# First sums of a graph network: gathers issued ahead into eight buffers, six per body between scatters, and no priming stores

## The chip, the cores and the metric

One core of a Trainium2 chip runs one launch of the kernel. The metric is device time in microseconds (us), the median over the runs shown. Engines are named TensorE (PE), VectorE (DVE), ScalarE (ACT), GpSimd (POOL) and SyncE (SP).

## The reference

```python
edge_index = jnp.stack([src, dst])                    # 25000 edges, dst sorted
h = jnp.maximum(_layernorm(x), 0.0)                   # x: 100000 nodes x 64, float32
x = x + _L0_gnn_ref(h, edge_index, W1, b1, W2, b2)    # agg = segment_sum(h[dst], src); MLP(agg + h)
h = jnp.maximum(_layernorm(x), 0.0)
x = x + _L1_gnn_ref(h, edge_index, edge_attr_32, ...) # five layers: MLP(x)[src] * MLP(edge), summed by dst, norm
return x
```

For every edge the first network takes the normed row of node dst and adds it to the sum of node src. src is in no order, so rows of x are gathered by one list and sums are scattered by another. The five layers behind it also need, for each edge and layer, a row made from the edge's attributes; these are made in the same stage as the first sums and stored as e_d.

## The kernel before

Four stages follow each other, each a block in which every engine has its own program: `setup_edges`, `first_sums`, `first_mlp` (the first network's MLP on all 98 tiles of nodes) and `layers`. The change lies in `first_sums` (lines 522 to 1208).

The edges are padded to 25 bodies of 1024, each eight tiles of 128 edges. Three things are done body by body, side by side:

- The sums. POOL gathers the rows of x by natd, one tile of 128 rows an instruction (L864, eight a body), into a slot of G. DVE norms them (L1055 to L1060) into H and signals act_in. DVE also compares the body's sources with each other (L1018, L1019), PE multiplies this pattern with H (L1160 to L1162), so that a source that stands twice in a pair of tiles is summed first; ACT copies the result to fs_sums (L917, summed). POOL scatters these sums into agg_d with addition in the DMA (L858, eight a body), at rows fs_addi that DVE makes (L1052, addrs).
- The edge rows of all five layers: PE and ACT (L1175 to L1186, L904, L911), stored by SP (L828).
- A search that places each source in the sorted list (L1197, L1198, L1077), and the statistics of four tiles of nodes (SP loads them, L823, DVE takes them, L1044).

The sums in agg_d are read and written by the transfer itself, so two scatters that may touch the same row must not be under way together. Two tiles of a pair are made free of that by the pattern; before the next pair POOL waits until both scatters have landed (`landed`, semaphores one_added). When all four pairs are in, POOL reports the body (L875, added). DVE waits for this report of two bodies back before it writes fs_addi (L1051), ACT before it writes fs_sums (L916); both tiles have two slots.

The programs are written by `staged(eng, count, *stages, turn=4)`: a list of steps, each with how many bodies it runs ahead; the middle of the bodies is a hardware loop of `turn` bodies, the first and last ones are written out. On POOL a gather step runs four bodies ahead, next_idx five: it copies the body's eight indices to a tile gi (L846) after waiting for act_in of four bodies earlier. The order in a body is: two scatters, two gathers, wait for the two scatters, four times. In front of the first scatter stand 32 gathers, and the wait for agg_zeroed.

agg_d is cleared by 16 stores of 1.5 MB that ACT issues (L890). SP's program begins with the lists; then it stores fs_junk to e_d once for each of the five layers and waits each time (L806, L807), so that the counters e_out stand at 16 when ACT first waits for them (L910); only then come the loads of each body, srcbc (L813) and ean (L816), the rows of nodes (L823) and the stores of edge rows (L828). Before its bodies DVE prepares weights for the layers (prepare_dve, L674).

E1 and E2 hold edge rows, G and the node rows XS lie in the large tile flags, which is used for its own purpose later.

Of the kernel before, what the change touches and what calls it, by code (L numbers as in the profile page):

```python
# [5 lines left out]
i32 = mybir.dt.int32  # L6
ALU = mybir.AluOpType
# [3 lines left out]
N = 100000  # L11
E = 25000
F = 64
# [7 lines left out]
P = 128  # L21
ET = 8
BE = ET * P
BODIES = -(-E // BE)
EP = BODIES * BE
GRP = BE // 2
# [6 lines left out]
NB = 8  # L33
# [23 lines left out]


CREDIT = 8


class Body:
# [71 lines left out]
def wait_apart(eng, passed, *waits):  # L134


    for semaphore, value in waits:
        eng.wait_ge(semaphore, value)
    eng.sem_inc(passed, 1)
# [382 lines left out]
def first_sums(nc, v):  # L522
# [12 lines left out]
    with semaphores(nc, "fs_") as sem, ExitStack() as ctx:  # L535
        def sb(name, shape, dt=fp32):
            return ctx.enter_context(nc.sbuf_tensor(name, shape, dt))
# [7 lines left out]
        eat = sb("eat", [P, 2, GRP])  # L545
        E1 = sb("fs_E1", [P, 4, GRP])
        E2 = sb("fs_E2", [P, L, GRP])
        at = v["ZEROS"] + PER * NB * F + BLK * NB * 6
        G = flags[:, at:at + 4 * ET * F].rearrange("p (w k f) -> p w k f", w=4, k=ET)
        H = sb("fs_H", [P, ET, F])  # L550
        eq = sb("fs_eq", [P, ET // 2, 3, P])
        junk = sb("fs_junk", [P, ET // 2, 3, P])
# [5 lines left out]
        rel = sb("fs_rel", [P, ET])  # L558
        away = sb("fs_away", [P, ET])
        addi = sb("fs_addi", [P, 2, ET], i32)  # L560
        gi = sb("fs_gi", [P, 4, ET], i32)
        t = norm_tiles(sb, ET, "fs")

        at = v["ZEROS"] + PER * NB * F
# [45 lines left out]
        xs_in = [sem(f"xs_in{q}") for q in range(PER)]  # L610
        ns_var, ns_log = sem("ns_var"), sem("ns_log")
        e_out = [sem(f"e_out{l}") for l in range(L)]
        gathered = [v["pool_sem"](f"gathered{w}") for w in range(4)]
        one_added = [v["pool_sem"](f"one_added{k}") for k in range(ET)]
        g_clear = sem("g_clear")
        E_SEMS = tuple(f"{k}{l}" for l in range(L) for k in ("e_up", "e1_", "e_down", "e2_"))
        body_sems = NORM_SEMS + ("sc_set", "eqs", "cnts", "oks", "firsts", "rels", "addrs", "act_in", "selected", "summed",
                                 "ea_turned", "eat_set", "copied", "added", "over", "sp_set", "seen0", "seen1") + E_SEMS + tuple(
                                     f"{k}{r}" for r in range(3) for k in ("search", "hits", "found", "counted"))
        s = {k: sem(k) for k in body_sems}  # L620
        passed, pe_passed = sem("pool_passed"), sem("pe_passed")
# [4 lines left out]
        U = sb("pr_U", [P, L, STEPS])  # L626
        gcen = sb("pr_gcen", [P, P])
        prod = sb("pr_prod", [F, STEPS * PAIRS])
        uz = sb("pr_uz", [F, NB * (NB + 1) * SROW])
        pr_turned, turned_set, short_mm, grown, grown_set = (sem(k) for k in ("pr_turned", "turned_set", "short_mm", "grown", "grown_set"))  # L630
        gi_set, last_mm, prod_set, prods_mm, uz_set, wrow_mm = (sem(k) for k in ("gi_set", "last_mm", "prod_set", "prods_mm", "uz_set", "wrow_mm"))
        scaled, prepared, pchain = sem("scaled"), sem("prepared"), sem("pchain")
# [157 lines left out]
        @block.sync  # L790
        def _(sp):
            for k in body_sems:
                sp.sem_inc(s[k], CREDIT)
            for h in (0, 1):
                lo, hi = h * EP // 2, (h + 1) * EP // 2
                for k, of, o in (("src", src_d, 1), ("cur", dst_d, 1), ("prv", dst_d, 0)):
                    sp.dma_start(raw[k][:, h, :], of[lo + o:hi + o].rearrange("(q j) -> q j", j=P)).then_inc(raw_in, 16)
            lo, hi = 2, EP // 2 + 2
            sp.dma_start(raw["nxt"][0:HT - 1, 0, :], dst_d[lo:hi - P].rearrange("(q j) -> q j", j=P)).then_inc(raw_in, 16)
            sp.dma_start(raw["nxt"][HT - 1:HT, 0, 0:P - 1], dst_d[hi - P:hi - 1].rearrange("(q j) -> q j", q=1)).then_inc(raw_in, 16)  # L800
            sp.dma_start(raw["nxt"][HT - 1:HT, 0, P - 1:P], dst_d[0:1].rearrange("(q j) -> q j", q=1)).then_inc(raw_in, 16)
            sp.dma_start(raw["nxt"][:, 1, :], dst_d[hi:hi + EP // 2].rearrange("(q j) -> q j", j=P)).then_inc(raw_in, 16)
            sp.wait_ge(lists, 1)
            sp.dma_start(flag_d.rearrange("(h q j) -> q h j", h=2, j=P), rowf["flag"][:]).then_inc(flags_out, 16)
            for l in range(L):
                sp.dma_start(e_d[l], junk[:].rearrange("p k m c -> p (k m c)")[:, 0:GRP]).then_inc(e_out[l], 16)  # L806
                sp.wait_ge(e_out[l], 16)  # L807
            sp.wait_ge(ea_copied, 32)

            def load(b):  # L810
                sp.wait_ge(s["eqs"], b.older)
                sp.wait_ge(s["over"], b.older)
                sp.dma_start(srcbc[:, b.u, :], src_d[bass.ds(b.i * BE + 1, BE)].rearrange("(o e) -> o e", o=1).to_broadcast([P, BE])).then_inc(src_in[b.u], 16)  # L813
                sp.wait_ge(s["ea_turned"], b.older)
                for a, lo in ((0, b.i * GRP), (1, EP - GRP - b.i * GRP)):
                    sp.dma_start(ean[:, b.u].rearrange("p (k a) f -> p a k f", a=2)[:, a],  # L816
                                 ea_d[bass.ds(lo, GRP), :].rearrange("(k p) f -> p k f", p=P)).then_inc(ea_in[b.u], 16)

            def load_rows(b):
                for h in (0, 1):  # L820
                    sp.wait_ge(s[f"seen{h}"], b.prev)
                    for q, tile, n in node_tiles(b, h):
                        sp.dma_start(XS[0:n, q], x[bass.ds(tile * BN, n * NB), :].rearrange("(p g) f -> p g f", g=NB)).then_inc(xs_in[q], 16)  # L823

            def store_e(b):
                for l in range(L):
                    sp.wait_ge(s[f"e2_{l}"], b.now)
                    sp.dma_start(e_d[bass.ds(b.i + l * BODIES, 1)].rearrange("o p c -> (o p) c"), E2[:, l, :]).then_inc(e_out[l], 16)  # L828

            staged(sp, BODIES, (1, load), (0, load_rows), (0, store_e))  # L830
            sp.wait_ge(flags_out, 16)
            sp.wait_ge(agg_zeroed, 16 * CLEARS)
            for l in range(L):
                sp.wait_ge(e_out[l], 16 * (BODIES + 1))

        @block.gpsimd
        def _(pool):
            nc.gpsimd.iota(places[:], pattern=[[2 * ET, P]], base=2 * ET, channel_multiplier=0,
                           allow_small_or_imprecise_dtypes=True).then_inc(places_set, 1)
            pool.wait_ge(lists, 1)  # L840
            pool.wait_ge(g_clear, 1)

            def next_idx(b):

                pool.wait_ge(s["act_in"], b.oldest)
                nc.gpsimd.tensor_copy(gi[:, b.w, :], natd[:, bass.ds(b.i * ET, ET)]).then_inc(s["copied"], 1)  # L846

            def ready(b):
                wait_apart(pool, passed, (s["act_in"], b.oldest), (s["copied"], b.now))

            def ready_to_add(b):

                pool.wait_ge(agg_zeroed, 16 * CLEARS)
                wait_apart(pool, passed, (s["addrs"], b.now), (s["summed"], b.now))

            def add_one(k):
                def step(b):
                    pool.indirect_dma_start(out=agg_d, out_offset=bass.IndirectOffsetOnAxis(ap=addi[:, b.u, k:k + 1], axis=0),  # L858
                                            in_=sums[:, b.u, k, :], in_offset=None, compute_op=ALU.add).then_inc(one_added[k], 16)
                return step  # L860

            def gather_one(k):
                def step(b):
                    pool.indirect_dma_start(out=G[:, b.w, k, :], out_offset=None, in_=x,  # L864
                                            in_offset=bass.IndirectOffsetOnAxis(ap=gi[:, b.w, k:k + 1], axis=0),
                                            bounds_check=N - 1, oob_is_err=False).then_inc(gathered[b.w], 16)
                return step

            def landed(k):
                def step(b):  # L870
                    wait_apart(pool, passed, (one_added[k], b.value("adds", (b.i + 1) * 16)))
                return step

            def all_added(b):
                pool.sem_inc(s["added"], 1)  # L875

            steps = [(4, ready), (0, ready_to_add)]
            for k in range(0, ET, 2):  # L880
                steps += [(0, add_one(k)), (0, add_one(k + 1)), (4, gather_one(k)), (4, gather_one(k + 1)), (0, landed(k)), (0, landed(k + 1))]
            staged(pool, BODIES, *steps, (0, all_added), (5, next_idx))

        @block.scalar
        def _(act):
# [43 lines left out]
        def _(dve):  # L929
# [119 lines left out]
            def front_add(b):  # L1049
# [1 line left out]
                dve.wait_ge(s["added"], b.older)  # L1051
                nc.vector.tensor_tensor(addi[:, b.u, :], rel[:], spare[:], ALU.add).then_inc(s["addrs"], 1)  # L1052

                dve.wait_ge(gathered[b.w], b.in4(8))
                norm_stats(nc, dve, t, s, b, G[:, b.w], 0, ET).then_inc(s["stats"], 1)  # L1055
                norm_moments(nc, dve, t, s, b, ET)
                nc.vector.scalar_tensor_tensor(t["ctr"][:], over(t["tw"][:], F), -0.5, G[:, b.w], ALU.mult, ALU.add).then_inc(s["centred"], 1)
                dve.wait_ge(s["centred"], b.now)
                dve.wait_ge(s["rstd"], b.now)
                nc.vector.scalar_tensor_tensor(H[:], t["ctr"][:], 0.0, over(t["rs"][:], F), ALU.max, ALU.mult).then_inc(s["act_in"], 1)  # L1060
# [21 lines left out]
                return step  # L1082

            dve.wait_ge(places_set, 1)
            staged(dve, BODIES, (1, front), (0, node_stats(0)), (1, front_add), (0, find(0)), (0, find(1)), (0, node_stats(1)), (0, find(2)), (1, passed_tiles))
            dve.wait_ge(s["found2"], BODIES + CREDIT)
            for r in range(3):
                dve.wait_ge(s[f"counted{r}"], BODIES + CREDIT)
# [962 lines left out]
```

## Time and profile before

| | us |
|---|---|
| median of 3 runs | 3712.14 |
| lowest, highest run | 3709.14, 3714.44 |
| the profiled execution, its own time | 3720.06 |
| its span in the profile | 3718.3 |
| first gather, first scatter, last report of a body in it | 57.73, 137.70, 844.8 |

The profile is that of one execution. Busy times are read by stretch; the waits give, for each instruction line, what ended the idle time before it; the timeline lists instructions with their start, their duration and, in brackets, the idle time of the engine before them and what ended it. "issue" is idle time in which the engine waited for nothing that the profile shows. A wait for several things is put down to the one that came last by the profile.

### The profile page before, as it was taken

The numbers are of one execution on the slowest core, as the hardware profiler recorded it, in microseconds if no ns is written. First come the engines' busy times: TensorE is split into PE (matmuls) and PEld (weight loads), VectorE is DVE, ScalarE is ACT, GpSimd is POOL, SyncE is SP. The second block draws the span as 40 slices with busy tenths as digits, with TensorE's granted clock in tenths as the row PEclk, the third lists the DMA queues.
The fourth block names the chain that finished last, engine by engine and source line by source line (L and its number), as shares of the span: only waits on it lengthen the run. The fifth ranks groups of instructions, "written<-read, shape, count | busy, mean of one in ns | idle before, by whom it ended". The sixth has DMA issues, their size and how long they took to land.

```text
span 3718.3 us, 56392 instructions
## 1 busy us (share of the span) xinstructions
PE 2457.9 (66%) x11786; PEld 1312.0 (35%) x11786; DVE 2471.9 (66%) x9881; ACT 2004.3 (54%) x5224; POOL 2062.5 (55%) x2017
## 2 busy tenths in 40 slices
PE   3776777666998366667587775787757775444433
PEld 2433344332443133333244442444434443111111
DVE  3656666665777378878599995989869996322322
ACT  0222222224666388888477884877758785222222
POOL 3477777750000777776255543555355552777776
PEclk9988888878999578888799997999879997555555
DMA  7644454436775233333333332333233332111210
GB/s 285 194 122 116 120 138 120 118 82 200 253 255 197 82 115 117 128 120 113 105 103 121 115 101 89 111 113 121 84 99 121 121 112 98 60 57 59 64 54 22
DMA packets 285728, 446.50 MB, mean 120 GB/s; under 512 B 111955, under 2 KB 122551, under 8 KB 283444
## 3 DMA queue, kind: packets, MB, share of 16 engines
q1 hardware_dynamic: 191480, 374.78, 30.4%
q0 software_dynamic: 80000, 36.56, 6.4%
q10 hardware_dynamic: 14096, 33.75, 2.4%
q14 instruction: 133, 1.09, 0.1%
q8 instruction: 19, 0.31, 0.0%
HBM read 267.98 MB, written 202.86 MB: 127 GB/s over the span
## 4 chain that ended last, share of the span: by engine, by line
DVE 21%; PE 15%; ACT 13%; issue 10%; POOL 4%; DMA 3%; DVEq 0%; POOLq 0%; ACTq 0%; SPq 0%
DVE ly_WT L1964 6%; ACT ly_NS L1787 4%; ACT ly_NS L1779 3%; PE banks L1631 3%; DVE ly_t_st L1918 3%; POOL ly_X L1562 2%; POOL ly_ST L1575 2%; DVE ly_tn_st L1946 2%; PE banks L1706 2%; DMA ly_ST<-st_d,ly_gi 2%; PE bank L1661 2%; DVE ly_WT L1982 2%; ACT ly_ST L1766 1%; PE banks L1638 1%; PE banks L1612 1%
## 5 line engine op out<-in xcount | busy, mean ns | idle before, releaser
L1575 POOL DMA_INDIRECT ly_ST<-st_d,ly_gi x800 | 864.5, 1081 | 586.4 <-issue 306.4
L1562 POOL DMA_INDIRECT ly_X<-x_d,ly_gi x400 | 413.6, 1034 | 127.7 <-issue 127.4
L858 POOL DMA_INDIRECT agg_d<-fs_sums,fs_addi x200 | 330.8, 1654 | 148.6 <-issue 70.1
L1964 DVE TENSOR_REDUCE ly_WT<-ly_SQ 125x10 f32<-125x640 f32 x400 | 325.0, 812 | 119.7 <-ACT ly_SQ L1808 118.6
L1631 PE MATMUL banks<-ly_XT,wcur 64*128 64x512 f32 x500 | 184.0, 821 | 223.1 <-ACT ly_XDT L1744 223.1
L1684 PE MATMUL banks<-rhs,ly_TT 64*125 64x320 f32 x1600 | 329.9, 516 | 0.0
L1612 PE MATMUL banks<-ident,ly_ST 128*128 128x128 f32 x500 | 104.1, 346 | 296.7 <-DMA ly_ST<-st_d,ly_gi 272.5
L1918 DVE BATCH_NORM_STATS2 ly_t_st<-bank 128x6 f32<-128x64 f32 x1000 | 143.1, 215 | 223.2 <-PE bank L1661 223.1
L1808 ACT ACTIVATE ly_SQ<-banks 125x640 f32<-125x640 f32 x400 | 276.8, 693 | 22.9 <-PE banks L1684 19.8
L864 POOL DMA_INDIRECT flags<-in_x_dram,fs_gi x200 | 214.4, 1072 | 69.2 <-issue 50.2
L1779 ACT ACTIVATE ly_NS<-bank,ly_t_nb,ly_t_rs 128x64 f32<-128x64 f32 x800 | 248.7, 443 | 0.0
L1787 ACT ACTIVATE ly_NS<-bank,ly_t_nb,ly_t_rs 128x64 f32<-128x64 f32 x800 | 245.9, 406 | 0.0
L1586 POOL DMA_INDIRECT out_dram<-ly_XD,ly_li x200 | 198.3, 991 | 72.4 <-issue 65.0
L1887 DVE SCALAR_TENSOR_TENSOR ly_MSG<-banks,wcur,ly_E 128x512 f32<-128x512 f32 x125 | 93.8, 750 | 182.6 <-PE banks L1640 182.5
L1555 POOL COPY ly_gi<-srci 128x8 int32 (+1 forms) x25 | 6.0, 241 | 361.0 <-SPq L1494 360.9
L1183 PE MATMUL bank<-eat,wall 64*128 64x512 f32 x150 | 106.9, 799 | 147.1 <-ACT fs_E L911 147.1
L1638 PE MATMUL banks<-ly_XT,wcur 128*128 128x512 f32 x250 | 173.7, 783 | 41.0 <-ACT ly_HB L1749 33.8
L1684 PEld LDWEIGHTS banks<-rhs,ly_TT 64*125 64x125 f32 x1600 | 157.3, 211 | 123.0 <-issue 104.5
L1739 ACT ACTIVATE ly_XT<-banks,wcur 128x512 f32<-128x512 f32 x25 | 19.5, 778 | 330.3 <-PE banks L1612 307.5
L1612 PEld LDWEIGHTS banks<-ident,ly_ST 128*128 128x128 f32 x500 | 78.4, 181 | 337.3 <-DMA ly_ST<-st_d,ly_gi 310.9
L1749 ACT ACTIVATE ly_HB<-banks,wcur 128x1024 f32<-128x1024 f32 x125 | 139.3, 1114 | 86.8 <-PE banks L1631 86.8
L1704 PE MATMUL banks<-wrow,ly_SST 48*125 48x512 f32 x200 | 122.8, 696 | 83.4 <-ACT ly_SST L1831 83.4
(348 smaller groups left out, 6487.0 us busy)
## 6 DMA issues: line engine op xcount, KB each, us to landing
ly_ST<-st_d SPq DMA_DIRECT2D x100, 512.0 KB, 5.7
st_d<-ly_NS SPq DMA_DIRECT2D x77, 512.0 KB, 6.2
e_d<-fs_E SPq DMA_DIRECT2D x125, 256.0 KB
ly_E<-e_d SPq DMA_DIRECT2D x125, 256.0 KB, 8.1
st_d<-ly_NS SPq DMA_DIRECT2D x25, 1024.0 KB, 7.3
out_dram<-ly_ON SPq DMA_DIRECT2D x102, 250.0 KB
agg_d<-flags ACTq DMA_DIRECT2D x16, 1566.5 KB, 30.3
ly_XN<-x_d SPq DMA_DIRECT2D x100, 250.0 KB
```

The costliest lines, as they stand in the source:

```text
L858: pool.indirect_dma_start(out=agg_d, out_offset=bass.IndirectOffsetOnAxis(ap=addi[:, b.u, k:k + 1], axis=0), in_=sums[:, b.u, k, :], in_of ...
L864: pool.indirect_dma_start(out=G[:, b.w, k, :], out_offset=None, in_=x, in_offset=bass.IndirectOffsetOnAxis(ap=gi[:, b.w, k:k + 1], axis=0) ...
L1562: pool.indirect_dma_start(out=X1[:, b.w, k, :], out_offset=None, in_=x1_d, in_offset=bass.IndirectOffsetOnAxis(ap=gi[:, b.w, k:k + 1], axi ...
L1575: pool.indirect_dma_start(out=ST[:, b.w, k, :], out_offset=None, in_=st_rows, in_offset=bass.IndirectOffsetOnAxis(ap=gi[:, b.w, k:k + 1], ...
L1612: last = nc.tensor.transpose(IN[:, k * P:(k + 1) * P], ST[:, b.w, 2 * k:2 * k + 2, :].rearrange("p a f -> p (a f)"), ident[:])
L1631: last = nc.tensor.matmul(PS2[:, a * GRP:(a + 1) * GRP], wcur[a * F:(a + 1) * F, W1_C:W1_C + HID], XT[a * F:(a + 1) * F, b.u, :], start=Tr ...
L1684: last = nc.tensor.matmul(NODES[q % 2][0:CP, a * GRP:a * GRP + LEAD], TT[a * F:(a + 1) * F, b.w, q * CP:(q + 1) * CP], rhs[a * F:(a + 1) * ...
L1779: last = nc.scalar.activation(NS[:, b.u, ET + g, :], BACK_DST[:, g * F:(g + 1) * F], ACT.Identity, bias=t1["nb"][:, g:g + 1], scale=t1["rs ...
L1787: last = nc.scalar.activation(NS[:, b.u, g, :], BACK_SRC[:, g * F:(g + 1) * F], ACT.Identity, bias=t1["nb"][:, ET + g:ET + g + 1], scale=t ...
L1808: nc.scalar.activation(SQ[:, q % 2], NODES[q % 2][0:CP, :].rearrange("p (a c) -> p a c", a=2)[:, :, 0:LEAD], ACT.Square).then_inc(sn[f"sq{ ...
L1918: last = nc.vector.bn_stats(t1["st"][:, g, :], BACK_DST[:, g * F:(g + 1) * F])
L1964: nc.vector.tensor_reduce(WT[:, b.u, 2 * q:2 * q + 2, :, 0], SQ[:, q % 2].rearrange("p a (l f) -> p a l f", f=F), AX.X, ALU.add).then_inc( ...
```

## The change

Priming: SP no longer stores fs_junk to e_d; it adds 16 to each counter e_out instead. Gathers: G becomes a tile of its own with eight slots (AHEAD), the indices are read from natd itself, so the tile gi, its copies and the semaphore copied go. POOL's program is written out for all 25 bodies. It issues 64 gathers, then waits for agg_zeroed, then adds body by body; between two scatters and the wait for them stand one or two gathers, six a body (RATE), so the last body with gathers is body 22, with four. A slot is written again when H of eight bodies back is done. DVE's loop is turned over eight bodies and takes G by b.x. The tile uz of the preparation moves into flags.

```diff
+AHEAD = 8
+RATE = 6
...
-        at = v["ZEROS"] + PER * NB * F + BLK * NB * 6
-        G = flags[:, at:at + 4 * ET * F].rearrange("p (w k f) -> p w k f", w=4, k=ET)
+        G = sb("fs_G", [P, AHEAD, ET, F])
...
-        gi = sb("fs_gi", [P, 4, ET], i32)
...
-        gathered = [v["pool_sem"](f"gathered{w}") for w in range(4)]
+        gathered = [v["pool_sem"](f"gathered{x}") for x in range(AHEAD)]
...
-        uz = sb("pr_uz", [F, NB * (NB + 1) * SROW])
+        at = v["ZEROS"] + PER * NB * F + BLK * NB * 6
+        uz = flags[0:F, at:at + NB * (NB + 1) * SROW]
...
             for l in range(L):
-                sp.dma_start(e_d[l], junk[:].rearrange("p k m c -> p (k m c)")[:, 0:GRP]).then_inc(e_out[l], 16)
-                sp.wait_ge(e_out[l], 16)
+                sp.sem_inc(e_out[l], 16)
...
-            steps = [(4, ready), (0, ready_to_add)]
-            for k in range(0, ET, 2):
-                steps += [(0, add_one(k)), (0, add_one(k + 1)), (4, gather_one(k)), (4, gather_one(k + 1)), (0, landed(k)), (0, landed(k + 1))]
-            staged(pool, BODIES, *steps, (0, all_added), (5, next_idx))
+            def add_two(i, k):
+                for h in (k, k + 1):
+                    pool.indirect_dma_start(out=agg_d, out_offset=bass.IndirectOffsetOnAxis(ap=addi[:, i % 2, h:h + 1], axis=0),
+                                            in_=sums[:, i % 2, h, :], in_offset=None, compute_op=ALU.add).then_inc(one_added[h], 16)
+
+            def landed(i, k):
+                wait_apart(pool, passed, (one_added[k], 16 * (i + 1)), (one_added[k + 1], 16 * (i + 1)))
+
+            def gather(lo, hi):
+
+                for tile in range(lo, min(hi, TILES)):
+                    i, k = divmod(tile, ET)
+                    if k == 0 and i >= AHEAD:
+                        wait_apart(pool, passed, (s["act_in"], i - AHEAD + 1 + CREDIT))
+                    pool.indirect_dma_start(out=G[:, i % AHEAD, k, :], out_offset=None, in_=x,
+                                            in_offset=bass.IndirectOffsetOnAxis(ap=natd[:, tile:tile + 1], axis=0),
+                                            bounds_check=N - 1, oob_is_err=False).then_inc(gathered[i % AHEAD], 16)
+
+            gather(0, AHEAD * ET)
+            pool.wait_ge(agg_zeroed, 16 * CLEARS)
+            for i in range(BODIES):
+                wait_apart(pool, passed, (s["addrs"], i + 1 + CREDIT), (s["summed"], i + 1 + CREDIT))
+                for k in range(0, ET, 2):
+                    add_two(i, k)
+                    at = AHEAD * ET + RATE * i
+                    gather(at + RATE * k // ET, at + RATE * (k + 2) // ET)
+                    landed(i, k)
+                pool.sem_inc(s["added"], 1)
...
-                dve.wait_ge(gathered[b.w], b.in4(8))
+                dve.wait_ge(gathered[b.x], b.in8(8))
...
-            staged(dve, BODIES, (1, front), (0, node_stats(0)), (1, front_add), (0, find(0)), (0, find(1)), (0, node_stats(1)), (0, find(2)), (1, passed_tiles))
+            staged(dve, BODIES, (1, front), (0, node_stats(0)), (1, front_add), (0, find(0)), (0, find(1)), (0, node_stats(1)), (0, find(2)), (1, passed_tiles), turn=8)
```

## Rows read from the trace of the kernel before

**Rows 1.** The page of the profile: span, busy time, the group of the gathers.

```profile
span 3718.3 us, 56392 instructions
...
PE 2457.9 (66%) x11786; PEld 1312.0 (35%) x11786; DVE 2471.9 (66%) x9881; ACT 2004.3 (54%) x5224; POOL 2062.5 (55%) x2017
...
L864 POOL DMA_INDIRECT flags<-in_x_dram,fs_gi x200 | 214.4, 1072 | 69.2 <-issue 50.2
```

**Rows 2.** Busy time by stretch: us, then each engine's busy us, clock, DMA share, GB/s.

```profile
102.00:137.00 35.00, 20.33 (x118) 9.96 (x118) 10.20 (x53) 8.22 (x14) 0.93 (x2) 1.00 0.57 202
```

**Rows 3.** The waits, 160 to 741 us: who waited for whom, us in total, times, longest.

```profile
DVE fs_addi L1052 <- POOLq L875: 107.1, 20, 8.9
...
POOL agg_d L858 <- issue: 60.8, 142, 2.1
...
POOL agg_d L858 <- DMA agg_d<-fs_sums,fs_addi: 26.7, 20, 2.0
...
DVE fs_sc L1012 <- issue: 10.9, 5, 2.6
```

**Rows 4.** Timeline of POOL before the first scatter: start, us, what [idle before <-releaser].

```profile
57.73 1.21 POOL L864 DMA_INDIRECT flags<-in_x_dram,fs_gi  x1 [6.70 <-issue]
...
101.21 1.00 POOL L864 DMA_INDIRECT flags<-in_x_dram,fs_gi  x1 [0.30 <-issue]
...
125.32 0.71 POOL L846 COPY fs_gi<-natd 128x8 int32<-128x8 int32 x1 [23.11 <-DVE fs_H L1060]
...
137.70 1.79 POOL L858 DMA_INDIRECT agg_d<-fs_sums,fs_addi  x1 [11.66 <-ACT fs_sums L917]
```

**Rows 5.** Timeline of SP's queue, before the first body.

```profile
51.10 49.22 SPq L806 DMA_DIRECT2D e_d<-fs_junk  x5
...
109.69 0.34 SPq L813 DMA_DIRECT2D srcbc<-src_d  x1
```

**Rows 6.** Timeline of DVE, start of body 0.

```profile
113.76 0.28 DVE L1018 TENSOR_SCALAR fs_eq<-srcbc,fs_sc 128x128 f32<-128x128 int32 x1 [14.20 <-issue]
```

**Rows 7.** Timeline of POOL, two marks of the body at 627.82 us.

```profile
642.57 1.74 POOL L858 DMA_INDIRECT agg_d<-fs_sums,fs_addi  x1 [1.43 <-DMA agg_d<-fs_sums,fs_addi]
...
656.86 1.95 POOL L858 DMA_INDIRECT agg_d<-fs_sums,fs_addi  x1 [1.03 <-issue]
```

**Rows 8.** The copies of gi: duration min/median/max in ns, first and last start.

```profile
L846 POOL COPY fs_gi<-natd x25: 187/194/715, 50.8 to 713.4; 128x8 int32 x20, 128x8 int32<-128x8 int32 x5
```

**Rows 9.** Timeline of POOL, pairs of body 21, starts of bodies 22 to 24.

```profile
742.38 1.63 POOL L858 DMA_INDIRECT agg_d<-fs_sums,fs_addi  x1 [0.30 <-issue]
...
748.27 1.57 POOL L858 DMA_INDIRECT agg_d<-fs_sums,fs_addi  x1 [2.29 <-DMA agg_d<-fs_sums,fs_addi]
...
755.64 1.74 POOL L858 DMA_INDIRECT agg_d<-fs_sums,fs_addi  x1 [3.93 <-DMA agg_d<-fs_sums,fs_addi]
...
762.35 1.55 POOL L858 DMA_INDIRECT agg_d<-fs_sums,fs_addi  x1 [3.01 <-DMA agg_d<-fs_sums,fs_addi]
...
769.32 1.55 POOL L858 DMA_INDIRECT agg_d<-fs_sums,fs_addi  x1 [3.56 <-DVE fs_addi L1052]
...
796.34 1.55 POOL L858 DMA_INDIRECT agg_d<-fs_sums,fs_addi  x1 [3.95 <-DVE fs_addi L1052]
...
820.25 3.27 POOL L858 DMA_INDIRECT agg_d<-fs_sums,fs_addi  x1 [2.59 <-issue]
```

**Rows 10.** The clears' line: issues and time to landing.

```profile
L890 ACTq DMA_DIRECT2D agg_d<-flags x16: 356/1284/4073, 40.1 to 65.3; - x16
...
DMA to landing us min/median/max: 5.2/30.3/46.0
```

**Rows 11.** DMA queues, 57 to 80 us: packets, MB, share of 16 engines.

```profile
q1 hardware_dynamic: 440, 0.58, 7.0%
q0 software_dynamic: 382, 0.40, 4.9%
```

**Rows 12.** POOL's reports that a body is added: first and last.

```profile
L875 POOLq EVENT_SEMAPHORE  x25: 17/17/17, 164.4 to 844.8; - x25
```

More of the change, by code:

```diff
@@ L617, in first_sums @@
         body_sems = NORM_SEMS + ("sc_set", "eqs", "cnts", "oks", "firsts", "rels", "addrs", "act_in", "selected", "summed",
-                                 "ea_turned", "eat_set", "copied", "added", "over", "sp_set", "seen0", "seen1") + E_SEMS + tuple(
+                                 "ea_turned", "eat_set", "added", "over", "sp_set", "seen0", "seen1") + E_SEMS + tuple(
                                      f"{k}{r}" for r in range(3) for k in ("search", "hits", "found", "counted"))
@@ L841, in _ @@
             pool.wait_ge(g_clear, 1)
[L843 to L874, printed above, removed]
+            def add_two(i, k):
+                for h in (k, k + 1):
+                    pool.indirect_dma_start(out=agg_d, out_offset=bass.IndirectOffsetOnAxis(ap=addi[:, i % 2, h:h + 1], axis=0),
+                                            in_=sums[:, i % 2, h, :], in_offset=None, compute_op=ALU.add).then_inc(one_added[h], 16)
@@ L1052, in front_add @@
                 nc.vector.tensor_tensor(addi[:, b.u, :], rel[:], spare[:], ALU.add).then_inc(s["addrs"], 1)
-                dve.wait_ge(gathered[b.w], b.in4(8))
-                norm_stats(nc, dve, t, s, b, G[:, b.w], 0, ET).then_inc(s["stats"], 1)
+                dve.wait_ge(gathered[b.x], b.in8(8))
+                norm_stats(nc, dve, t, s, b, G[:, b.x], 0, ET).then_inc(s["stats"], 1)
                 norm_moments(nc, dve, t, s, b, ET)
-                nc.vector.scalar_tensor_tensor(t["ctr"][:], over(t["tw"][:], F), -0.5, G[:, b.w], ALU.mult, ALU.add).then_inc(s["centred"], 1)
+                nc.vector.scalar_tensor_tensor(t["ctr"][:], over(t["tw"][:], F), -0.5, G[:, b.x], ALU.mult, ALU.add).then_inc(s["centred"], 1)
                 dve.wait_ge(s["centred"], b.now)
```

## The prediction

> **What bounds the kernel now.** I read the page first: no engine is busy for more than about two thirds of the span [rows 1], so the bound has to be found stage by stage. The busy times by stretch show the hole to look for: from 102 to 137 us POOL, which issues the gathers and scatters of the first sums, is busy for 0.93 of 35 us [rows 2]. The waits of the stage behind it say who sets the pace [rows 3]: from 160 to 741 us, 20 bodies, DVE waits 107.1 us, 5.4 us a body, for POOL's report that the scatters of a body are done. POOL's scatters wait only for issue and for POOL's own transfers. Nobody holds POOL up, so its pace is the stage's.
>
> The start has another bound, to be read in the order of time. POOL issues 32 gathers from 57.73 to 102.2 us, then waits 23.11 us for H of body 0 and 11.66 us for its sums, and the first scatter stands at 137.70 [rows 4]. SP had been storing five priming tiles, one waiting for the other, and its first load of srcbc leaves only at 109.69 us [rows 5]. DVE stood idle for 14.20 us before it compares from 113.76 [rows 6], so it was ready at 99.6. From 113.76 to the first scatter it is 23.9 us.
>
> From then on 21 bodies have gathers, 137.70 to 742.38 us, **28.79 us** each; the other engines would need 28.8 - 5.4 = 23.4. In a body, two scatters are followed by two gathers, and the next two scatters wait until the first two have landed. The marks of one body [rows 7] show both kinds of cover: at 642.57 the gathers were done and 1.43 us more went by until the landing; at 656.86 the gathers, the copy of gi (0.19 us [rows 8]) and 1.03 us of issue covered the landing entirely. The last four bodies have no gathers and show the pauses bare [rows 9]: in body 21 they are 2.29, 3.93, 3.01 and 3.56 us after the four pairs, and body 21 lasts 26.94, body 22 27.02, body 23 23.91 us. Eight gathers at 1.07 us and 0.3 of issue each are 11 us of POOL's time, and yet they cost the body only 28.8 - 27.0 = 1.8 us; the rest fills pauses.
>
> **The body after the change.** It has six gathers, after the four pairs in the pattern 1, 2, 1, 2. One takes 0.30 + 1.0 + 0.30 = 1.6 us, less than the bare pauses in its two places, 2.29 and 3.01. Two take 2.9 us, less than those in theirs, 3.93 and 3.56. All six are hidden in a pause like these, so I take the bare **27.0 us** for every body with gathers. The copies of gi (0.2 us, and 0.7 us more issue than elsewhere), the jumps of POOL's loop and its register work are gone in the bare bodies too; nothing is added for them. Bounds: not below 24.3, which is body 23 (few loads beside it), with 0.4 for a short pause that two gathers would stretch; not above 27.9, today's body less the copy's 0.9. I choose 27.0 because bodies 21 and 22 do the same scatters beside nearly the same loads and stores.
>
> A rule of the Trainium skill speaks against counting a removed gather as won time (DMA: Bandwidth & Descriptors, Anatomy of one DMA): a DMA issued from GpSimd has a fixed cost of about 2.0 us, mostly the receipt of the write. By it a pair's pause cannot shrink with what stands in it, and the sum is the one below, 33 us. Without it, each gather counts in full, which is rival 4, 60 us. The trace agrees with the rule: no bare pause in [rows 9] is under 2.29 us.
>
> **The start after the change.** 64 gathers are issued instead of 32. In a row they come every 1.31 us (1.0 busy, 0.30 idle, the row at 101.21 in [rows 4]), so they end at 57.7 + 64 x 1.31 = 141.6 and the first scatter starts at about **142.0**: 4.3 us later than now, for 32 gathers put into idle time. Two other things must be there by then, and are. Body 0: without the priming stores SP's loads leave at about 51 us. Beside the clears they are slow; but DVE can't begin before 99.6, and 23.9 us from there is 123.5. Loads that landed only at 110 would still give 134. The clears: the last is issued at 65.3 us and the longest took 46.0 to land [rows 10], so they end by 111; the loads now beside them may cost some us. From 57 to 80 us SP's queue had 7.0% of the engines' time, POOL's 4.9% [rows 11], and the rest was the clears. The larger clearing of the gather buffers (twice the columns, DVE) lies where POOL waits for the lists; uncovered it would cost under 2 us.
>
> **The other edits.** DVE's loop covers eight bodies instead of four, three turns instead of six. What DVE loses or wins there is hidden by its wait for POOL, 27.0 - 23.4 = 3.6 us a body. Gathers now wait for H of eight bodies back, seven bodies old when asked. The last gather of body 23 is issued while body 21 is added, and DVE asks for it when body 21 is reported: near, but the report waits for later scatters. uz in the flags tile and three more semaphores to clear: nothing.
>
> **The sum.** First scatter 142.0; bodies 0 to 22 at 27.0 make 621.0; body 23 as now 23.9; body 24 as now, 820.25 to the last report at 844.8 [rows 9, 12], 24.6. Last report at 811.5 instead of 844.8: **33.3 us** less. As terms: 21 x 1.79 = 37.6 won, 4.3 lost. All behind it starts earlier and is the same code. The profiled execution took 3720.06 us (span 3718.3), 7.9 above the median of the three runs, 3712.14; it becomes 3686.8, and the median **3679**.
>
> **The rivals.**
> 1. The forecast: POOL stays the bound and the pauses hold the gathers. Body 26.2 to 27.7, gain 17 to 52 us, 3660 to 3695. For it: bodies 21 and 22. Chance 0.77.
> 2. The long pauses shrink. They are long where loads and stores cross a landing; if these fall elsewhere, as engines and POOL drift apart, a body nears body 23: at 25 us the gain is 33 + 23 x 2 = 79, at 26 it is 56. Against: DVE still starts each body on POOL's report, so the transfers keep their places. Chance 0.08, about 3645.
> 3. The pauses grow: loads that were hidden under two gathers show after one. Body 28.0, gain 33 - 23 = 10 us, 3702. For it: 1.43 us of open landing at 642.57. Against: body 21's one-gather pauses. Chance 0.05.
> 4. Gathers count in full: 21 bodies win 2 x 1.4 + 0.9 = 3.7 us, 78 in all; bodies 21 and 22 get ten gathers, 14 us; 4 lost at the start. Gain 60, 3652. The bare bodies speak against it. Chance 0.03.
> 5. Slower: **DVE becomes the bound.** Its loop body doubles, and each of the five jumps in the stretch showed 2.2 us of idle time, 10.9 in all [rows 3]. If code of that length stalled DVE throughout, its 23.4 us would have to grow past (844.8 - 142.0)/25 = 28.1 to undo the gain, and past 28.4 to be slower by over 0.2%. At 30 us the stage ends at 892, 47 us later: 3759. Half as many jumps speak against it. Chance 0.03.
> 6. POOL can't run ahead: the second 32 gathers stall while the clears fill the engines, or the clears land after 142. First scatter at 155: 3692; at 180: 3717. Against: POOL's queue moved 0.40 MB from 57 to 80 us [rows 11], and 16 gathers of 32 KB (128 rows of 64 numbers), 0.52 MB, were issued then; it kept nearly up. Chance 0.04.
>
> **The numbers.** 0.2% is 7.4 us, about what a measurement of this kernel can tell from no change. Faster by more than that: rivals 1, 2 and 4 and most of 3 and 6, 0.94. Slower: most of 5, 0.03. Between: 0.03. The range is that of the forecast, with a us added above for cases 3 and 6, which it holds in part; outside are 2, 4, 5 and their rest, 0.2.
>
> **What the changed profile would show.** Right: SP's first load of srcbc at about 51 us; 64 gathers in a row to 142 and the first scatter within 1 us of them; bodies of 27 us; POOL waiting for its own transfers by about 0.7 to 1.4 us after the one-gather pairs, and never for ACT or DVE; DVE still waiting for POOL, 3 to 4 us a body; the last report at 811. Wrong in the start, if POOL waits behind its 64th gather; wrong in the body, if the mean of bodies 0 to 22 leaves 26.2 to 27.7; wrong in the bound, if scatters wait for fs_addi or fs_sums.

## The result and the profile after

The changed kernel takes **3732.40 us** (median of 5 runs, 3728.80 to 3733.41), the one before on the same chip 3712.14 (5 runs, 3709.14 to 3714.48): a ratio of 1.0052 [1.0037, 1.0067]. It is slower by 20 us. The forecast was 3679, in a range of 3660 to 3696: wrong in its sign. The profiled execution took 3732.52 us, next to its median; that of before lay 7.9 above its own.

The page of the changed kernel, to be held against [rows 1], and the row of its q14, the DMA queue that the profile names "instruction" (133 packets, 1.09 MB in all before):

```profile
span 3730.9 us, 56126 instructions
...
PE 2471.4 (66%) x11786; PEld 1314.2 (35%) x11786; DVE 2467.3 (66%) x9881; ACT 2004.5 (54%) x5224; POOL 2053.7 (55%) x1992
...
q14 instruction: 191, 1.56, 0.1%
...
L857 POOL DMA_INDIRECT fs_G<-in_x_dram,natd x200 | 211.6, 1058 | 80.9 <-issue 57.7
```

The busy times are those of before within 14 us. So I went through the stages in the order of time, with the marks of the forecast.

**The start.** Timeline of the kernel after: POOL's first and last gather before the scatters, the first scatter, then SP's first load of srcbc, then DVE's first compare:

```profile
52.40 1.21 POOL L857 DMA_INDIRECT fs_G<-in_x_dram,natd  x1 [20.17 <-DVE rowf_flag L950]
...
136.28 1.00 POOL L857 DMA_INDIRECT fs_G<-in_x_dram,natd  x1 [0.30 <-issue]
137.59 1.62 POOL L845 DMA_INDIRECT agg_d<-fs_sums,fs_addi  x1 [0.30 <-issue]
```

```profile
52.20 0.92 SPq L813 DMA_DIRECT2D srcbc<-src_d  x1
```

```profile
100.04 0.28 DVE L1006 TENSOR_SCALAR fs_eq<-srcbc,fs_sc 128x128 f32<-128x128 int32 x1
```

All 64 gathers run in a row and the first scatter follows at once, as forecast, at 137.59 us where 142.0 was said: the first gather stands at 52.40, and was expected where it stood before, at 57.73 [rows 4]. The stretch of 102 to 142 us, against [rows 2]:

```profile
102.00:142.00 40.00, 34.03 (x178) 16.69 (x179) 22.75 (x127) 15.41 (x27) 31.15 (x30) 1.00 0.64 204
```

POOL, busy for 0.93 of 35 us before, is busy for 31.15 of 40.

**The bodies.** The waits of the kernel after, 165 to 736 us, to be held against [rows 3], and POOL's reports, against [rows 12]:

```profile
DVE fs_addi L1040 <- POOLq L870: 86.6, 21, 6.2
...
POOL agg_d L845 <- issue: 81.4, 138, 3.8
...
POOL agg_d L845 <- DMA agg_d<-fs_sums,fs_addi: 30.3, 20, 2.4
...
POOL agg_d L845 <- DVE fs_addi L1040: 7.3, 10, 1.0
```

```profile
L870 POOLq EVENT_SEMAPHORE  x25: 17/17/17, 164.0 to 811.9; - x25
```

POOL still sets the pace: DVE waits for it for 4.1 us a body (86.6 / 21). The first scatter of body 23:

```profile
763.58 1.54 POOL L845 DMA_INDIRECT agg_d<-fs_sums,fs_addi  x1 [3.36 <-DVE fs_addi L1040]
```

So a body takes (763.58 - 137.59) / 23 = 27.2 us; 27.0 was forecast. The last report comes at **811.9**, forecast 811.5, 844.8 before. Up to here the kernel is 32.9 us ahead.

**The layers.** Here the lead goes. ACT's ly_XDT stands once in each body of each layer. Its rows, queried in windows of one layer each, show the first and the last start (layers 0 to 4), first of the kernel before:

```profile
L1744 ACT ACTIVATE ly_XDT<-banks,wcur x25: 761/761/769, 1264.8 to 1790.1; 128x512 f32<-128x512 f32 x25
L1744 ACT ACTIVATE ly_XDT<-banks,wcur x25: 761/761/777, 1845.5 to 2231.3; 128x512 f32<-128x512 f32 x25
L1744 ACT ACTIVATE ly_XDT<-banks,wcur x25: 761/761/779, 2286.7 to 2674.1; 128x512 f32<-128x512 f32 x25
L1744 ACT ACTIVATE ly_XDT<-banks,wcur x25: 761/761/777, 2728.6 to 3114.2; 128x512 f32<-128x512 f32 x25
L1744 ACT ACTIVATE ly_XDT<-banks,wcur x25: 778/779/779, 3163.6 to 3673.3; 128x512 f32<-128x512 f32 x25
```

and of the kernel after:

```profile
L1732 ACT ACTIVATE ly_XDT<-banks,wcur x25: 761/761/770, 1235.2 to 1759.9; 128x512 f32<-128x512 f32 x25
L1732 ACT ACTIVATE ly_XDT<-banks,wcur x25: 761/761/778, 1815.1 to 2215.2; 128x512 f32<-128x512 f32 x25
L1732 ACT ACTIVATE ly_XDT<-banks,wcur x25: 760/761/778, 2271.9 to 2672.2; 128x512 f32<-128x512 f32 x25
L1732 ACT ACTIVATE ly_XDT<-banks,wcur x25: 761/762/779, 2728.0 to 3130.2; 128x512 f32<-128x512 f32 x25
L1732 ACT ACTIVATE ly_XDT<-banks,wcur x25: 777/779/779, 3180.4 to 3686.0; 128x512 f32<-128x512 f32 x25
```

The lead is 29.6 us at layer 0, 30.4 at layer 1, 14.8 at layer 2, 0.6 at layer 3 and -16.8 at layer 4. Of the 32.9 us at the last report, some 3 are gone by layer 0, which itself keeps the rest; layers 1, 2 and 3 lose 15.6, 14.2 and 17.4 us, with not one line of their code changed. ly_XDT itself takes its 761 ns as before, so something waits. DVE's program for layers 1 to 3 is a hardware loop over the layers, and in it one over the bodies, 4 a turn; ly_RV stands at the head of this inner loop. What that line waited for in the three layers, before:

```profile
L1974 DVE SCALAR_TENSOR_TENSOR ly_RV<-ly_NV,ly_WT x75: 171/172/175, 1851.9 to 3120.0; 125x8 f32<-125x8 f32 x75
its engine sat idle before it (us, times) until:
  DVE ly_WT L1964: 17.0, 75
```

and after:

```profile
L1962 DVE SCALAR_TENSOR_TENSOR ly_RV<-ly_NV,ly_WT x75: 170/172/185, 1821.9 to 3136.8; 125x8 f32<-125x8 f32 x75
its engine sat idle before it (us, times) until:
  issue: 41.5, 12
  DVE ly_WT L1952: 14.3, 63
```

Twelve times, 41.5 us in all, DVE now stands still in these layers where nothing that the profile shows holds it, and never in the kernel before. Twelve is four a layer: five turns have four jumps back to the head. One of them in the timeline of DVE after:

```profile
1966.71 0.81 DVE L1952 TENSOR_REDUCE ly_WT<-ly_SQ 125x10 f32<-125x640 f32 x1
1971.72 0.17 DVE L1962 SCALAR_TENSOR_TENSOR ly_RV<-ly_NV,ly_WT 125x8 f32<-125x8 f32 x1 [4.19 <-issue]
```

The DMA queues show what could fill such a pause. The row of q14 (packets, MB, share) in layers 1 to 3, before:

```profile
q14 instruction: 38, 0.31, 0.1%
```

and after:

```profile
q14 instruction: 100, 0.82, 0.2%
```

62 more packets of 8.2 KB each (0.82 MB / 100): about five for each jump.

### The profile page after: what moved, and what is told of

The parts are those of the page before. It is cut to its first block, busy times and chain, and to the rows that moved or that the text cites. A ratio compares the mean times of both kernels' runs of the same rounds, so it can differ in the third digit from the quotient of the medians.

```text
span 3730.9 us, 56126 instructions
## 1 busy us (share of the span) xinstructions
PE 2471.4 (66%) x11786; PEld 1314.2 (35%) x11786; DVE 2467.3 (66%) x9881; ACT 2004.5 (54%) x5224; POOL 2053.7 (55%) x1992
## 4 chain that ended last, share of the span: by engine, by line
DVE 21%; PE 15%; ACT 13%; issue 11%; POOL 5%; DMA 3%; DVEq 0%; POOLq 0%; ACTq 0%; SPq 0%
DVE ly_WT L1952 5%; ACT ly_NS L1775 4%; ACT ly_NS L1767 3%; PE banks L1619 3%; DVE ly_t_st L1906 3%; POOL ly_X L1550 3%; POOL ly_ST L1563 2%; PE banks L1694 2%; DMA ly_ST<-st_d,ly_gi 2%; DVE ly_tn_st L1934 2%; PE banks L1692 2%; DVE ly_WT L1970 2%; PE bank L1649 1%; PE banks L1626 1%; ACT ly_ST L1754 1%
## 5 line engine op out<-in xcount | busy, mean ns | idle before, releaser
L857 POOL DMA_INDIRECT fs_G<-in_x_dram,natd x200 | 211.6, 1058 | 80.9 <-issue 57.7
L1692 PE MATMUL banks<-wrow,ly_SST 48*125 48x512 f32 x200 | 132.4, 747 | 119.3 <-ACT ly_SST L1819 119.1
```

Of the source, the lines that this page charges most:

```text
L857: pool.indirect_dma_start(out=G[:, i % AHEAD, k, :], out_offset=None, in_=x, in_offset=bass.IndirectOffsetOnAxis(ap=natd[:, tile:tile + 1] ...
```

## The experiments

**Theory A: where DVE's code lies.** The inner loop of layers 1 to 3 is refetched at each jump because it came to lie otherwise against the blocks in which instructions are fetched. `turn=8` writes eight bodies of the first sums into DVE's program in place of four; counted in the built program, the loop of the first sums grew from 587 to 1169 instructions, and everything behind it moved by 582. Its rival was that something else of the change reaches into the layers (the larger SBUF footprint, the written-out program of POOL, the engines' changed offsets to each other). The tool that tells them apart is padding: instructions that take room and are never executed. I put memsets in the branch of `setup_edges` that sorts, which this input does not take.

**1. The changed kernel, shifted by 186 instructions**: back to the place modulo 256 that the loop had before.

```diff
             with dve.If(unsorted > 0):
+                for _ in range(186):
+                    nc.vector.memset(s_rank[:], 0.0)
```

> The changed kernel with 186 memsets in the branch of setup_edges that sorts an unsorted list, which is not taken: nothing more is executed, but DVE's code behind it lies 186 instructions further on. By my count of the built program DVE's loop over the bodies of layers 1 to 3 is 305 instructions long; it began at 2032 before and begins at 2614 now, and with 186 more it stands where it stood before, counted in blocks of 256. Theory A (DVE's longer program in the first sums moved the loops of the layers, so that every turn has to fetch code again): the 12 idle stretches of 3.1 to 4.2 us at ly_RV in layers 1 to 3 are gone, the layers lose nothing, and the time is 3732 - 46 = 3686, between 3680 and 3690. Theory B (the layers are slower because data tiles, DRAM tensors or semaphores lie elsewhere): no change, 3732. Theory C (POOL's written-out program moved POOL's loops): no change, 3732.

Measured: 3678.57 us (3676.70 to 3679.09), before on the same chip 3713.66, ratio 0.9905 [0.9889, 0.9922]. Dead instructions made the changed kernel 54 us faster. Its row for layers 1 to 3:

```profile
L1964 DVE SCALAR_TENSOR_TENSOR ly_RV<-ly_NV,ly_WT x75: 170/172/174, 1817.6 to 3081.4; 125x8 f32<-125x8 f32 x75
its engine sat idle before it (us, times) until:
  DVE ly_WT L1954: 17.0, 75
```

No stall is left, and q14 is back at 130 packets. The time is 1.4 us under the range that theory A gave: I had taken the loss as 46 us, and it is 54. It is the 3679 of the prediction.

**2. The kernel before, shifted by 70**: to the place that the loop has in the changed kernel.

```diff
             with dve.If(unsorted > 0):
+                for _ in range(70):
+                    nc.vector.memset(s_rank[:], 0.0)
```

> The kernel before with 70 memsets in the same branch that is not taken; DVE's loop of layers 1 to 3 then stands where it stands in the changed kernel, counted in blocks of 256 instructions. Theory A: 12 new idle stretches of 3 to 4 us on DVE, 3712 + 46 = 3758, between 3750 and 3762. Theories B and C: 3712.

Measured: 3762.93 us (3758.01 to 3769.12), ratio 1.0136 [1.0119, 1.0153], with 12 stalls of 40.0 us in all and 191 packets on q14. That is 0.9 us over the range of theory A. Nothing of the change is in this kernel, and it has the whole loss. The rows of the loop's head:

```profile
L1976 DVE SCALAR_TENSOR_TENSOR ly_RV<-ly_NV,ly_WT x75: 171/172/218, 1851.7 to 3164.1; 125x8 f32<-125x8 f32 x75
its engine sat idle before it (us, times) until:
  issue: 40.0, 12
```

**3. The kernel before with DVE's longer turn alone.**

```diff
-            staged(dve, BODIES, (1, front), ..., (1, passed_tiles))
+            staged(dve, BODIES, (1, front), ..., (1, passed_tiles), turn=8)
```

> The kernel before with one edit of the change alone: DVE's loop in the first sums is turned over eight bodies. That makes DVE's program 583 instructions longer. Theory A: the first sums stay as they are (POOL is their bound) and the layers lose 46 us: 3758, between 3750 and 3762. Theories B and C: 3712, or a few us off by the jumps.

Measured: 3768.44 us (3766.42 to 3772.91), ratio 1.0153 [1.0136, 1.0170]; 12 stalls, 41.0 us; 189 packets. It is 6 us over the range that I gave. That one edit of the change brings the loss of the layers, which take 1361.6 us here and 1362.0 in run 2. The 5.5 us more than in run 2 stand in the first sums. Reports of the bodies in run 3:

```profile
L875 POOLq EVENT_SEMAPHORE  x25: 17/17/17, 164.4 to 851.9; - x25
```

The last one comes 5.7 us later than in run 2 (846.2) and 7.1 later than before [rows 12]. So with four slots of G and POOL's old program the longer turn was not free in its own stage either; two bodies take 31.5 us or more, and why was not traced.

**4. The changed kernel, shifted by 256**: if places count modulo 256, nothing may change.

```diff
             with dve.If(unsorted > 0):
+                for _ in range(256):
+                    nc.vector.memset(s_rank[:], 0.0)
```

> The changed kernel with 256 memsets in the branch that is not taken, so that all of DVE's later code moves by exactly one block of 256 instructions. Theory A in the form that only the place within a block counts: as slow as the changed kernel, 3732, between 3728 and 3736, with the 12 idle stretches. If any shift of DVE's code would repair it: about 3686.

Measured: 3730.04 us (3727.53 to 3735.07), ratio 1.0049 [1.0033, 1.0066]; 12 stalls, 41.7 us. As expected: 256 dead instructions cost nothing and cure nothing. The effect is one of place, not of length or of the padding itself.

**5 and 6. The grid.** By the Trainium skill (Runtime: NRT & Kernel Launch, Instruction fetch mechanics) most engines hold two blocks of 16 KiB, 256 instructions each, refilled in order, and a branch out of the two has to wait for a fetch. With this grid I chose two places, expecting that loops with stalls would lose them: the changed kernel shifted by 110, and the kernel before shifted by 160, where layer 0's loop, too, would lose its stalls.

```diff
             with dve.If(unsorted > 0):
+                for _ in range(110):
+                    nc.vector.memset(s_rank[:], 0.0)
```

> The changed kernel with 110 memsets in the branch that is not taken. From which places in a block of 256 the 305-instruction loop of layers 1 to 3 was slow and fast so far, 110 should leave it fast; and the 390-instruction loop of layer 0, which stalled 2.4 to 3.1 us at each of its four jumps in every kernel so far (about 10 us), begins early enough in a block to lie in two of them. Theory A: none of the 16 idle stretches at ly_RV is left, 3678.6 - 10 = 3669, between 3664 and 3673. If only the place that the kernel before had is fast: 3732. If layer 0's stalls have another cause: 3679.

> The kernel before with 160 memsets in the branch that is not taken, which puts both loops of the layers near where they stand in the run with 110. Theory A: layer 0's stalls go here too, 3713.7 - 10 = 3703, between 3698 and 3707; the difference to the changed kernel at its good place is the worth of the first sums alone, 31 to 36 us. If the kernel before already stood at the best place: 3713.

Both missed. Run 5: 3736.17 us (3727.65 to 3740.30), ratio 1.0050 [1.0033, 1.0068], 12 stalls of 47.6 us in all, as slow as unshifted. Run 6: 3711.96 us (3708.21 to 3716.97), ratio 0.9992 [0.9982, 1.0002]: layers 1 to 3 without a stall, and in layer 0 the four that every kernel here has. The head of run 5's loop:

```profile
L1964 DVE SCALAR_TENSOR_TENSOR ly_RV<-ly_NV,ly_WT x75: 170/172/219, 1820.4 to 3142.9; 125x8 f32<-125x8 f32 x75
its engine sat idle before it (us, times) until:
  issue: 47.6, 12
```

So 256 is not the grid. The size of a q14 packet, 8.2 KB, gives another: with the 16 KiB for 256 instructions of that section of the Trainium skill, a packet holds an estimated 128. The loop of layers 1 to 3 has 305 instructions, 2 x 128 + 49, so it touches three blocks of 128 in most places and four in 48 of 128. Layer 0's loop has 390, 3 x 128 + 6, and touches at least four wherever it lies. If three stay loaded and four don't, the stalls and their absence so far follow.

**7 and 8. Two places by the grid of 128**, with the same lines and other counts.

```diff
-                for _ in range(110):
+                for _ in range(32):
```

> The changed kernel with 32 memsets in the branch that is not taken. The start of the 305-instruction loop, counted in blocks of 128 instructions (the size of a code fetch in the profiles, 1.09 MB in 133 packets, is 8.2 KB), stood at 54, 54, 55, 54 and 36 in the slow kernels and at 112, 112 and 16 in the fast ones. 305 is 2 x 128 + 49: the loop touches four blocks from 49 of the 128 places and three from the others, and these starts fit one such window, from 17 to 36 at its lower edge to 64 to 83 at its upper one. With 32 the start is at 86: fast, 3679, between 3675 and 3684, no stall at ly_RV in layers 1 to 3. If blocks of 256 with two lines were the rule (the window that held 54 would be 49 wide in 256 and could not hold 164, where the run with 110 stood): no forecast; if only 186 of all shifts is good: 3732.

Measured: **3673.95 us** (3667.61 to 3679.88), ratio 0.9893 [0.9876, 0.9909], 5 us under the 3679 that I expected and one under the lower edge. The expectation counts 49 places with four blocks; 305 instructions give 48, which moves no place of the table below. 32 dead instructions do what 186 did. The loop's head:

```profile
L1964 DVE SCALAR_TENSOR_TENSOR ly_RV<-ly_NV,ly_WT x75: 171/172/175, 1816.4 to 3077.1; 125x8 f32<-125x8 f32 x75
its engine sat idle before it (us, times) until:
  DVE ly_WT L1954: 16.9, 75
```

```diff
-                for _ in range(32):
+                for _ in range(128):
```

> The changed kernel with 128 memsets in the branch that is not taken: by blocks of 128 its loop starts where the changed kernel's does, at 54. Slow, 3732, between 3727 and 3737, with 12 stalls of 3 to 4 us. By blocks of 256 it stands at 182, which no kernel had.

Measured: 3733.80 us (3728.99 to 3738.63), ratio 1.0053 [1.0036, 1.0070]; 12 stalls, 41.5 us. One period of 128 on, it is the unshifted kernel again.

The ten kernels without and with padding side by side (runs 9 and 10 stand at place 112, too, have no stall and take 1311.3 and 1314.0 us); the kernel before had medians of 3712.14 to 3715.48 in the different comparisons. The place is that of the loop's first instruction as counted in the built program, modulo 128; it is relative, since where a block begins on the chip isn't seen. Layers 1 to 3 are from the first ly_XDT of layer 1 to the first of layer 4:

| kernel | place | median us | stalls, us | layers 1 to 3, us |
|---|---|---|---|---|
| before + 160 | 16 | 3711.96 | none | 1312.2 |
| after + 32 | 86 | 3673.95 | none | 1310.5 |
| before | 112 | 3712.14 | none | 1318.1 |
| after + 186 | 112 | 3678.57 | none | 1313.5 |
| after + 110 | 36 | 3736.17 | 12, 47.6 | 1372.2 |
| before + 70 | 54 | 3762.93 | 12, 40.0 | 1362.0 |
| after | 54 | 3732.40 | 12, 41.5 | 1365.3 |
| after + 256 | 54 | 3730.04 | 12, 41.7 | 1364.7 |
| after + 128 | 54 | 3733.80 | 12, 41.5 | 1367.3 |
| before, turn=8 | 55 | 3768.44 | 12, 41.0 | 1361.6 |

No kernel with stalls is under 1361 us in the layers and none without over 1319. The places with stalls, 36 to 55, and those without around them, 16 and 86, agree with one window of 48 bad places; it begins between 17 and 36. Modulo 256 the places with stalls are 54, 55, 164 and 182 and those without 86, 144 and 240, which would take two windows.

DVE's other loops are a check that needs no run. Those of 77 instructions (the first network's MLP) and 119 (layer 4) can't touch more than two blocks of 128, and show no such idle time at their heads before or after. Those of 390, 587 and 1169 and the loop over layers 1 to 3, 681 with what it encloses, touch four or more wherever they lie, and all show it. Two of them in the kernel after, the loop of the first sums and, by its head wcur, the one over the layers (7.1 to 9.2 us for its two jumps in all twelve traces):

```profile
DVE fs_sc L1000 <- issue: 4.3, 2, 2.3
...
DVE wcur L1993 <- issue: 7.1, 2, 3.6
```

q14 agrees: in the kernel before it has 34 packets in layer 0, whose loop stalls, and 15 in layer 1, whose loop doesn't; in the kernel after 35 and 36.

**9. The priming stores alone** taken out of the kernel before.

```diff
             for l in range(L):
-                sp.dma_start(e_d[l], junk[:].rearrange("p k m c -> p (k m c)")[:, 0:GRP]).then_inc(e_out[l], 16)
-                sp.wait_ge(e_out[l], 16)
+                sp.sem_inc(e_out[l], 16)
```

> The kernel before with the priming stores alone replaced by adding 16 to e_out (no other edit, DVE's code stays where it is). POOL still issues 32 gathers until 102 us; SP's loads leave at 51 us, body 0 is compared from about 99.6 and its sums are ready at 123 to 128, the clears end by 115: first scatter at 124 to 129 instead of 137.7, bodies as before at 28.8. So 3713.7 - 11 = 3703, between 3699 and 3706. If the start is bound by the clears or by ean, which now load beside each other: first scatter near 137, 3713.

Measured: 3702.58 us (3696.36 to 3707.95), ratio 0.9966 [0.9956, 0.9976]. The first scatter of this kernel, 137.70 before [rows 4]:

```profile
125.93 1.79 POOL L857 DMA_INDIRECT agg_d<-fs_sums,fs_addi  x1 [11.57 <-ACT fs_sums L916]
```

It comes 11.8 us earlier, and the ratio makes 12.6 us of the whole, as expected. So this part alone is worth over a third of the gain that was forecast, and the 64 gathers then take its gain at the start back (137.59) to win more in the bodies.

**10. Eight gathers a body instead of six**, at the good place. All 200 gathers are then issued by the end of body 16, and bodies 17 to 22 have none: a body with eight, six and no gathers can be read beside each other.

```diff
-RATE = 6
+RATE = 8
...
             with dve.If(unsorted > 0):
+                for _ in range(186):
+                    nc.vector.memset(s_rank[:], 0.0)
```

> The changed kernel with RATE = 8 and the 186 memsets in the branch that is not taken (so that the layers are as in the kernel before): two gathers after every pair, in bodies 0 to 16, and none after. As many gathers in all. Theory of the pauses: the first and third pause, 2.4 and about 2.8 us with one gather, become 3.04 us or more, 0.9 to 1.2 us a body, so 17 bodies cost 15 to 20 us more and bodies 17 to 22 win nothing: 3678.6 + 16 = 3695, between 3690 and 3700. Theory that gathers count in full (rival 4 of the prediction): the same number of gathers, no change, 3679.

Measured: 3687.83 us (3684.56 to 3696.72), ratio 0.9933 [0.9911, 0.9956]: 9 us more than run 1, 2 us under the lower edge that I gave the theory of pauses. The first scatters of bodies 0, 17 and 23 in it:

```profile
137.13 1.62 POOL L847 DMA_INDIRECT agg_d<-fs_sums,fs_addi  x1 [0.30 <-issue]
...
613.15 1.62 POOL L847 DMA_INDIRECT agg_d<-fs_sums,fs_addi  x1 [0.30 <-issue]
...
772.45 1.54 POOL L847 DMA_INDIRECT agg_d<-fs_sums,fs_addi  x1 [2.94 <-DVE fs_addi L1042]
```

and, of run 1, those of bodies 0 and 23:

```profile
137.40 1.62 POOL L847 DMA_INDIRECT agg_d<-fs_sums,fs_addi  x1 [0.30 <-issue]
...
765.18 1.54 POOL L847 DMA_INDIRECT agg_d<-fs_sums,fs_addi  x1 [3.97 <-DVE fs_addi L1042]
```

The last report is at 821.0 us here and at 812.8 in run 1, so the loss is in the first sums. A body with eight gathers takes (613.15 - 137.13) / 17 = 28.0 us, one without (772.45 - 613.15) / 6 = 26.6, one with six (765.18 - 137.40) / 23 = 27.3. Eight gathers cost 11 us of POOL's time and 1.45 of the body's; six cost 0.75. The pauses hold nearly all of them. The bodies without gathers come last, though, and differ among themselves (25.1 to 27.7 us), so these two prices are estimates.

## Why the prediction was wrong

**What failed** is the sentence "All behind it starts earlier and is the same code". It is the same code at another place. Before it, under the other edits, `turn=8` was costed as a matter of the first sums alone: "What DVE loses or wins there is hidden by its wait for POOL". Within the first sums of the changed kernel that held, DVE still waits there (in run 3, beside POOL's old program, the stage ended 7.1 us later, for a cause that wasn't traced). What it missed is that the 582 instructions this edit adds move every later loop of DVE. Runs 1 and 2 show it in both directions: the changed kernel without the misplacement takes 3678.57, the kernel before with it 3762.93; run 3 shows that this edit alone brings it. Between the changed kernel and run 1 the layers differ by 1365.3 - 1313.5 = 51.8 us and the medians by 53.8, for 12 jumps: 4.3 us each, of which 3.5 stand as idle time at the head.

**The forecast's sum held, apart from that**, in part by luck. 3679 was said, and run 1 gives 3678.57, run 7 3673.95. By its parts:

- The start: right in what happens (64 gathers in a row, DVE, the loads and the clears all in time), 4.4 us too late in the mark, 137.59 for 142.0. The 64 gathers took what was said (84 us said, 85 measured). Mis-sized was the point from which I counted: the first gather came 5.3 us earlier. It had stood 6.70 us behind the first copy of gi [rows 4], which the change removes; later gathers followed their copies after 0.9 us, so the copy and its signal alone don't explain it, and what else went is open. It isn't the priming: in run 9 the first gather is at 57.84.
- The body: 27.0 said, 27.2 measured, within 26.2 to 27.7. The two errors, 4.4 too late and 23 x 0.22 too little, cancel by luck, as do those of bodies 23 and 24 (1.1 longer, 1.3 shorter), and so the last report was right within 0.4 us.
- The bound: POOL, right; DVE's wait was said to be 3 to 4 us a body and is 4.1. The 7.3 us that the profile puts to fs_addi in 21 bodies are no sign against it. Body 23's scatters need the 24th write of fs_addi; the row at 763.58 is put to the 25th, at 762.8, which DVE makes when it hears that body 22 is in. What held POOL there was the landing, as in the two rows of [rows 9] that name fs_addi.
- The priming stores were no term of the sum, only a condition for body 0. Alone they are worth 12.6 us (run 9).

**The rivals.** 2 to 4 and 6 did not come: the pauses neither shrank nor grew, gathers do not count in full (run 10), the second 32 gathers did not stall. Rival 5 had the right engine, the right edit and even the right sign of it, code that stalls DVE at its jumps. It looked for the price in the loop that was edited, where the jumps fell from five to two, and not in the loops behind it. The number that should have warned me was in [rows 3]: 2.2 us of idle at each jump of the old loop, and four like it in layer 0 of the same trace (10.2 us), told that jumps cost something in this kernel. That the jumps of layers 1 to 3 cost nothing stood in the same trace, and I never asked what kept them free.

**What stays open.** Where on the chip a block begins was not found, nor the exact edges of the window of bad places. That three blocks stay and four don't is a reading of ten places and of the loops that this kernel happens to have; no loop was lengthened or shortened to test it. It also doesn't say why a jump brings five packets and not four. Of the 4.3 us a jump costs, 0.8 are not in the idle time at the head and weren't followed. That the packets are fetches of DVE's code and not of another engine's is argued from their number moving with DVE's padding alone. And in the kernel before the layers take 1318.1 us against 1312.2 when shifted to place 16, both without stalls at the head; its profiled execution was 7.9 us above its median, which may be all of it.

## What to carry to other kernels

An edit that changes how many instructions an engine's program has also moves every hardware loop behind it, and a loop that, by the reading above, barely fits what the engine keeps loaded can then stall at every jump, in a stage that nobody touched. Before costing a change of unrolling, look at the idle time labelled "issue" at the heads of all later loops of that engine and at the count of instruction packets; after it, compare both. When a change that should win loses, try the same kernel with a few dozen unexecuted instructions ahead of the loop: here 32 of them turned 3732 into 3674 us, 1.1% better than the kernel before instead of 0.5% worse.

## What the runs showed of the hardware that I had not expected

- Instructions that are never executed changed the time by some 50 us, 1.3 to 1.6% of it, in either direction: -54 for 186 and -58 for 32 of them ahead of the changed kernel, +49 for 70 ahead of the kernel before, and within 4 us of nothing for 110, 128 or 256 in the one and 160 in the other.
- A jump back to the head of DVE's loop costs no visible time in a loop of 305 instructions at a good place, and 2.7 to 4.6 us of idle time at a bad one (3.1 to 4.2 in the changed kernel). In the loop of 390 it costs 2.4 to 3.1 us at every place tried, 9.9 to 10.8 us in layer 0 of every kernel here.
- The place fits a count modulo 128 instructions: places 54 and 182, 128 apart, are both slow, and one window of 48 in 128 holds all slow places and no fast one. 128 instructions are the estimate above for a packet of 8.2 KB. The Trainium skill's blocks of 256 with two of them held (Runtime: NRT & Kernel Launch, Instruction fetch mechanics) do not agree with it: by them run 5 had to be free of stalls, since its place 164 and the slow 54 don't fit into one window of 48 in 256. That a branch out of what is held must wait for a fetch does agree, with 12 stalls and 62 more packets in the changed kernel.
- The additional packets are nothing to the DMA engines (q14 has 0.2% of their time in those layers); the price is all in the engine that waits for them.
